# A macaron transformer block on eight cores: five small loads joined into two, and new orders of work on three engines

## The chip, the cores and the metric

The kernel runs on the 8 cores of one Trainium2 chip. Each core has a matrix engine (TensorE, PE in the profile; PEld is its weight load), a vector engine (VectorE, DVE), a scalar engine (ScalarE, ACT), GpSimd (POOL) and SyncE (SP), which here only issues transfers. The engines run their own instruction streams and meet through semaphores. The metric is the device time of the slowest core in microseconds (us). Three runs of the kernel before took 143.94, 144.08 and 144.53 us.

## The reference

Sixteen sequences of 256 tokens with 128 features pass through a feed-forward block, an attention block and the same feed-forward block again.

```python
x = x + 0.5 * ffn(layernorm(x))
x = x + attn(layernorm(x))        # layernorm again inside, with ln_w, ln_b
x = x + 0.5 * ffn(layernorm(x))

# ffn: route each token to 8 of 64 experts, limited to the best 4 of 8 groups
scores = sigmoid(x @ router_w.T)
sfc = scores + correction_bias
# group score = sum of its two best; keep 4 groups; take the 8 best experts of them
tw = scores[top8]; tw = 2.5 * tw / (tw.sum() + 1e-20)
routed = sum over e of combine[:, e] * (relu(x @ up_w[e]) ** 2 @ down_w[e])   # 64 wide each
shared = relu(x @ shared_up_w) ** 2 @ shared_down_w                            # 256 wide

# attn: 16 heads of 8; q and k rotated by angles (theta); weights 1 + s + s*s/2, normalised
```

## The kernel before

Each core holds two sequences (CB = 2) and works on four units: q = 0 and 1 are the first feed-forward block of its two sequences, q = 2 and 3 the second. The attention of the two sequences (u = 0, 1) lies between. All experts are computed for all tokens: shared and routed weights form 34 chunks of 128 hidden columns, taken in pairs, so a unit has 17 steps and the kernel 68. The steps are numbered through, n = 0 to 67. One step is

- **up n** on PE (`pe_up`): two chunks times the transposed input. Steps 0 to 11 use the full-precision weights (L370, here called whole ups), the later ones three matmuls in a split form (L374 to L376), which needs `up_hi` from ACT (`act_high`, "high:k") and `up_lo` from DVE (`dve_low`, "low:k") of the piece k of the weights, and the split input (`xT_hi`, `xT_lo`);
- **relu n** and **square n** on ACT (L383, L388);
- **weigh n** on DVE (L402): times `root`, the routing weights of the unit. Step 0 of unit 0, the shared expert, is weighed with `root_shared`; the first steps of the later units are not weighed;
- **down n** on PE (L417; for unit 3 L420).

Three PSUM banks hold the results of ups, so up n waits for relu n-3. Thirty buffers `r` hold what lies between relu and down.

The routing weights come by a chain: `dve_norm` and `dve_scale` (statistics and inverse deviation of x by tokens, "norm", "scale"), `pe_router`, `act_sigmoid` ("sig"), `dve_route` in six parts ("route:q.part"), `pe_transpose_c` ("ccT"), `act_root` ("root"). For unit 0 the input of the ups comes another way: a transposed copy `first` is loaded, centred with a matmul (`pe_transpose_x`, "xT:0") and `dve_centre`, and the deviation is put into the weights, so that ups can begin before the statistics are there. The first weigh of unit 0 with `root`, and so every down but down 0, waits for root:0. For the other units x by tokens is normalised and transposed on PE against the identity `ident`.

The order of all this is written out by hand. Two tables (`DOWNS_BEFORE`, `SQUARES_BEFORE`) merge downs into ups on PE and squares into relus on ACT; `PE_SIDE`, `ACT_SIDE` and `DVE_SIDE` say at which place of these orders the side jobs stand. Every engine takes its list strictly in order, so a job that waits holds up all behind it.

Loads go out on two queues, SP's and ACT's. Up weights come in five pieces (chunks 0-1, 2-5, 6-13, 14-23, 24-33) of 128 to 640 KB; up 0, 1, 3, 7 and 12 are the first to need a new piece. PE begins with eight matmuls on a constant (`warm_up`) while the first load is on its way.

Of the kernel before, what the change touches and what calls it, by code (L numbers as in the profile page):

```python
# [16 lines left out]
CORES = 8  # L17
# [37 lines left out]
)  # L55
SQUARES_BEFORE = (
# [3 lines left out]
)  # L60
PE_SIDE = {
# [4 lines left out]
}  # L66
ACT_SIDE = {
# [4 lines left out]
}  # L72
DVE_SIDE = {
# [50 lines left out]
ROUTER_IN = (E, E)  # L124
ATTN_IN = (D, 2 * D, D, VW, 1, 1, 1, 1)
ANGLES_IN = (KT, KT, KT, 1)
# [64 lines left out]
def build(nc, x, first_xT, ident_in, router_in, angles_in, attn_in, up_w, down_w, out):  # L191
    with ExitStack() as ctx:
# [3 lines left out]
        def sem(name):  # L196
# [9 lines left out]
        router_b = sb("router_b", [P, sum(ROUTER_IN)])  # L206
        rw, biasB = cut(router_b, ROUTER_IN)
        ident = sb("ident", [P, P])[:]
# [4 lines left out]
        angles_b = sb("angles_b", [P, sum(ANGLES_IN)])  # L213
        pos, base, sign, theta = cut(angles_b, ANGLES_IN)
# [6 lines left out]
        x0 = sb("x0", [P, CB, BS, D])  # L221
# [55 lines left out]
                   ["first", "ident", "x0", "x1", "early", "angles", "attn"]  # L277
# [47 lines left out]
        def x_in(q):  # L325
            return (x0 if q < CB else x2)[:, q % CB]
# [99 lines left out]
        def dve_norm(dve, own, q):  # L426

            ve = nc.vector
            own.ready()
            if q < CB:  # L430
                dve.wait_ge(load_of[f"x{q}"], 16)
            for s in range(BS):
                i = ve.bn_stats(out=stats[:, s], in_=x_in(q)[:, s])
            own.done(i)
            for s in range(BS):
                i = ve.bn_aggr(out=mv[:, s], in_=stats[:, s])
            own.done(i)
            own.last(ve.tensor_scalar(variance[:, q], mv[:, :, 1], EPS, None, ALU.add))
# [50 lines left out]
        def pe_router(pe, q):  # L489
            pe.wait_ge(S["xTf"], q + 1)  # L490
            if q == 0:
                pe.wait_ge(load_of["early"], 16)
# [18 lines left out]
        def pe_shared(pe):  # L511
            pe.wait_ge(S["spread"], 1)
            pe.wait_ge(load_of["ident"], 16)
# [8 lines left out]
        def dve_route(dve, own, q, part):  # L522
# [3 lines left out]
            if part == 0:  # L526

                dve.wait_ge(S["sig"], q + 1)
                if q == 0:
                    dve.wait_ge(load_of["early"], 16)  # L530
# [315 lines left out]
        def pool_angles(pool, own):  # L846
            ve = nc.gpsimd
            q, rest, product = th[:, 1:2], th[:, 2:3], th[:, 4:5]
            pool.wait_ge(load_of["angles"], 16)
# [56 lines left out]
        def _(sp):  # L906
# [5 lines left out]
            load(up_raw, up_w, 0, "up0")  # L912
            load(up_raw, up_w, 1, "up1")
            sp.dma_start(x0[:, 0], x[:, 0]).then_inc(load_of["x0"], 16)
            for k in range(2, len(PIECES)):
                load(up_raw, up_w, k, f"up{k}")
            for k in range(len(PIECES)):
# [8 lines left out]
        def _(act):  # L926
            act.dma_start(router_b[:], router_in).then_inc(load_of["early"], 16)
            act.dma_start(ident, ident_in).then_inc(load_of["ident"], 16)
            act.dma_start(angles_b[:], angles_in).then_inc(load_of["angles"], 16)
# [205 lines left out]
```

## Time and profile before

| | |
|---|---|
| median of three runs | 144.08 us (143.94 to 144.53) |
| the profiled execution's own time | 143.62 us |
| its span on the slowest core, first to last instruction | 141.8 us |
| spans of the eight cores | 140.7 to 141.8 us |
| PE busy | 135.5 us, 96% |
| PEld busy | 127.0 us, 90% |
| DVE busy | 103.5 us, 73% |
| ACT busy | 92.9 us, 66% |
| POOL busy | 8.7 us, 6% |

The profile's own slices (40 of 3.5 us, busy share in tenths) show where the engines are idle:

```profile
PE   7968999899999999999999999999999999999992
DVE  0257895999997999976749689999767586930561
ACT  2287999999289996431099988993010699902950
DMA  4799980000000000000000000000000001000001
GB/s 105 147 308 298 343 302 10 2 0 0 0 0 5 2 0 0 5 0 0 0 0 5 0 2 0 0 5 0 0 0 0 0 9 37 0 0 5 0 0 37
```

PE is below nine tenths only in the first slices and in the last. The loads fill the first six slices. In a row of the timeline a matmul's duration reaches past the start of the next one, since they are pipelined; the distance of starts is what a matmul costs.

### The profile page before, as it was taken

Reading aid. Unit: us, or ns where it says so; the run is one execution under the profiler, and the core shown is the slowest. Engines: PE = TensorE matmul, PEld = TensorE weight load, DVE = VectorE, ACT = ScalarE, POOL = GpSimd, SP = SyncE. Lnnn points to the kernel's source line nnn. Section 1 sums busy time; section 2 is a strip of 40 time slices with the busy share of each in tenths; the row PEclk is TensorE's granted clock in tenths of the full one; section 3 lists DMA queues with packets and bytes.
Section 4 is the critical chain, followed back from the end, with each engine's and each line's share of the span. In section 5 each row is a group of like instructions: output and inputs, shape, how many; then the busy total and the mean of one; then the engine's idle time right before and its main releaser. Section 6 shows DMA issues by size and latency. Waiting matters only on the chain.

```text
span 141.8 us, 2670 instructions; the slowest of 8 cores (140.7 to 141.8 us)
## 1 busy us (share of the span) xinstructions
PE 135.5 (96%) x920; PEld 127.0 (90%) x920; DVE 103.5 (73%) x384; ACT 92.9 (66%) x183; POOL 8.7 (6%) x33
## 2 busy tenths in 40 slices
PE   7968999899999999999999999999999999999992
PEld 7847879788899999998899999999988999999992
DVE  0257895999997999976749689999767586930561
ACT  2287999999289996431099988993010699902950
POOL 0047000009000000000000000000000000000000
PEclk9999999999999999999999999999999999999999
DMA  4799980000000000000000000000000001000001
GB/s 105 147 308 298 343 302 10 2 0 0 0 0 5 2 0 0 5 0 0 0 0 5 0 2 0 0 5 0 0 0 0 0 9 37 0 0 5 0 0 37
DMA packets 2749, 5.77 MB, mean 41 GB/s; under 512 B 432, under 2 KB 1584, under 8 KB 2736
## 3 DMA queue, kind: packets, MB, share of 16 engines
q1 hardware_dynamic: 2160, 5.32, 12.2%
q10 hardware_dynamic: 576, 0.29, 0.8%
q8 instruction: 7, 0.11, 0.4%
q14 instruction: 6, 0.05, 0.1%
HBM read 5.34 MB, written 0.26 MB: 40 GB/s over the span
## 4 chain that ended last, share of the span: by engine, by line
PE 84%; DMA 6%; DVE 5%; issue 1%; SPq 1%; ACT 1%; DVEq 0%
PE banks L417 31%; PE banks L420 11%; PE banks L374 9%; PE banks L376 9%; PE banks L375 9%; DMA up_raw<-up_w 6%; PE banks L799 4%; PE banks L774 4%; DVE up_lo L351 1%; DVE r L402 1%; DVE best_in L533 1%; PE banks L496 1%; PE banks L370 1%; PE banks L678 1%; PE banks L675 1%
## 5 line engine op out<-in xcount | busy, mean ns | idle before, releaser
L383 ACT ACTIVATE r<-banks 128x512 f32<-128x512 f32 x68 | 40.4, 600 | 17.3 <-PE banks L376 14.8
L402 DVE TENSOR_TENSOR r<-r,root 128x512 f32<-128x512 f32 x64 | 40.9, 688 | 11.7 <-ACT r L388 9.0
L417 PE MATMUL banks<-r,down_raw 128*128 128x256 f32 x204 | 48.4, 381 | 0.5 <-DVE r L402 0.5
L388 ACT ACTIVATE r<-r 128x512 f32<-128x512 f32 x68 | 42.9, 641 | 0.7
L417 PEld LDWEIGHTS banks<-r,down_raw 128*128 128x128 f32 x204 | 36.9, 190 | 4.8 <-DVE r L402 0.7
L374 PE MATMUL banks<-xT_hi,up_hi 128*128 128x256 f32 x112 | 35.1, 313 | 0.3 <-DVE up_lo L351 0.3
L376 PE MATMUL banks<-xT_hi,up_lo 128*128 128x256 f32 x112 | 31.3, 279 | 0.0
L375 PE MATMUL banks<-xT_lo,up_hi 128*128 128x256 f32 x112 | 31.3, 279 | 0.0
L374 PEld LDWEIGHTS banks<-xT_hi,up_hi 128*128 128x128 f32 x112 | 21.1, 189 | 1.1 <-issue 0.7
L375 PEld LDWEIGHTS banks<-xT_lo,up_hi 128*128 128x128 f32 x112 | 21.1, 189 | 0.3
L376 PEld LDWEIGHTS banks<-xT_hi,up_lo 128*128 128x128 f32 x112 | 21.0, 188 | 0.0
L420 PE MATMUL banks<-down_raw,r 128*128 128x128 f32 x136 | 15.8, 275 | 0.0
L420 PEld LDWEIGHTS banks<-down_raw,r 128*128 128x128 f32 x136 | 15.5, 192 | 0.0
L370 PE MATMUL banks<-xTf,up_raw 128*128 128x256 f32 x48 | 11.5, 385 | 1.9 <-DMA up_raw<-up_w 1.7
L370 PEld LDWEIGHTS banks<-xTf,up_raw 128*128 128x128 f32 x48 | 8.8, 190 | 3.6 <-ACT r L383 1.7
L822 ACT ACTIVATE attn_room<-banks 128x256 f32<-128x256 f32 x2 | 0.8, 383 | 10.4 <-PE banks L817 10.4
L799 PE MATMUL banks<-up_raw 128*128 128x144 f32 x40 | 5.9, 286 | 0.0
L774 PE MATMUL banks<-va,up_raw 128*128 128x129 f32 x48 | 5.7, 275 | 0.0
L774 PEld LDWEIGHTS banks<-va,up_raw 128*128 128x128 f32 x48 | 5.6, 192 | 0.1
L351 DVE TENSOR_TENSOR up_lo<-up_raw,up_hi 128x1280 fp32r<-128x1280 f32 (+3 forms) x5 | 5.3, 1058 | 0.3
L799 PEld LDWEIGHTS banks<-up_raw 128*128 128x128 f32 x40 | 5.4, 190 | 0.1
L1033 PE MATMUL banks<-means 128*128 128x128 f32 x20 | 4.4, 400 | 1.1 <-DVE means L987 1.1
(146 smaller groups left out, 126.4 us busy)
## 6 DMA issues: line engine op xcount, KB each, us to landing
up_raw<-up_w SPq DMA_DIRECT2D x2, 640.0 KB, 10.3
down_raw<-down_w SPq DMA_DIRECT2D x2, 640.0 KB, 12.5
up_raw<-up_w SPq DMA_DIRECT2D x1, 512.0 KB, 8.4
down_raw<-down_w SPq DMA_DIRECT2D x1, 512.0 KB, 10.4
attn_b<-attn_in SPq DMA_DIRECT2D x1, 330.0 KB, 13.3
up_raw<-up_w SPq DMA_DIRECT2D x1, 256.0 KB, 6.1
down_raw<-down_w SPq DMA_DIRECT2D x1, 256.0 KB, 9.7
out<-x SPq DMA_DIRECT2D x2, 128.0 KB, 1.7
```

The lines of the kernel that those rows point to most:

```text
L351: nc.vector.tensor_tensor(up_lo[:, a:b], up_raw[:, a:b], up_hi[:, a:b].bitcast(F32), ALU.subtract)\
L370: i = nc.tensor.matmul(h, up_raw[:, c], xTf[:, b], start=True, stop=True)
L374: nc.tensor.matmul(h, up_hi[:, c], xT_hi[:, b], start=True, stop=False)
L375: nc.tensor.matmul(h, up_hi[:, c], xT_lo[:, b], start=False, stop=False)
L376: i = nc.tensor.matmul(h, up_lo[:, c], xT_hi[:, b], start=False, stop=True)
L383: nc.scalar.activation(r[:, n % NR], H[n % NH], ACT.Relu).then_inc(S["relu"], 1)
L388: nc.scalar.activation(r[:, n % NR], r[:, n % NR], ACT.Square, scale=0.5 if p == 0 and q else 1.0)\
L402: nc.vector.tensor_tensor(r[:, n % NR], r[:, n % NR], weights, ALU.mult).then_inc(S["weighted"], 1)
L417: i = nc.tensor.matmul(ACC, down_raw[:, c], r[:, n % NR, k], start=c == 0, stop=c == NC - 1)
L420: i = nc.tensor.matmul(SUM[:, s], r[:, n % NR, k, s * P:(s + 1) * P], down_raw[:, c], start=c == 0 and s == 0, stop=c == NC - 1 and s == B ...
L774: i = nc.tensor.matmul(ST[half][:, k], kf[:, STATE[half * (NF // 2) + k], s], va[:, u, s, 0:D + 1], start=(s == 0), stop=(s == BS - 1))
L799: i = nc.tensor.matmul(OUT[:, s], lhs, rmat[:, k], start=(k == 0), stop=(k == NF - 1))
```

## The change

The identity, the router's weights with the bias, the angles and the two x by tokens were five transfers. They become two: `seen_in` (x of the first sequence, router weights, bias; 192 KB) alone on ACT's queue, and `later_in` (x of the second sequence, identity, angles; 216.5 KB) on SP's queue behind the third piece of up weights. The x of the first sequence no longer stands on SP's queue between the second and the third piece. Consumers read the same values from slices of the two bundles and wait on `load_seen` or `load_later`. All five order tables are new. No arithmetic is changed.

```diff
-ROUTER_IN = (E, E)
+SEEN_IN = (BS * D, E, E)
 ATTN_IN = (D, 2 * D, D, VW, 1, 1, 1, 1)
-ANGLES_IN = (KT, KT, KT, 1)
+LATER_IN = (BS * D, P, KT, KT, KT, 1)
...
-        router_b = sb("router_b", [P, sum(ROUTER_IN)])
-        rw, biasB = cut(router_b, ROUTER_IN)
-        ident = sb("ident", [P, P])[:]
+        seen_b = sb("seen_b", [P, sum(SEEN_IN)])
+        x_first, rw, biasB = cut(seen_b, SEEN_IN)
+        later_b = sb("later_b", [P, sum(LATER_IN)])
+        x_second, ident, pos, base, sign, theta = cut(later_b, LATER_IN)
...
             if q < CB:
-                dve.wait_ge(load_of[f"x{q}"], 16)
+                dve.wait_ge(load_of[("seen", "later")[q]], 16)
...
             sp.dma_start(first[:], first_xT).then_inc(load_of["first"], 16)
-            load(up_raw, up_w, 0, "up0")
-            load(up_raw, up_w, 1, "up1")
-            sp.dma_start(x0[:, 0], x[:, 0]).then_inc(load_of["x0"], 16)
-            for k in range(2, len(PIECES)):
+            for k in range(len(PIECES)):
                 load(up_raw, up_w, k, f"up{k}")
+                if k == 2:
+                    sp.dma_start(later_b[:], later_in).then_inc(load_of["later"], 16)
...
-            act.dma_start(router_b[:], router_in).then_inc(load_of["early"], 16)
-            act.dma_start(ident, ident_in).then_inc(load_of["ident"], 16)
-            act.dma_start(angles_b[:], angles_in).then_inc(load_of["angles"], 16)
-            act.dma_start(x0[:, 1], x[:, 1]).then_inc(load_of["x1"], 16)
+            act.dma_start(seen_b[:], seen_in).then_inc(load_of["seen"], 16)
...
 DOWNS_BEFORE = (
-    0, 0, 0, 0, 0, 0, 0, 0, 0, 0, 0, 1, 1, 1, 1, 1, 1, 15, 16, 17, 17, 18, 18, 18, 18, 18, 18, 18,
+    0, 0, 0, 0, 0, 0, 0, 0, 0, 0, 0, 1, 1, 3, 4, 5, 8, 11, 11, 12, 17, 17, 17, 17, 17, 18, 18, 18,
...
```

The last two lines say how many downs stand before each up: before up 13 one in the old order and three in the new, before up 17 fifteen and eleven.

**PE, the first 12 to 13 ups.** Before, from the ninth up (the six matmuls of ups 8 to 10) on; L515 is the transpose for the shared weights, L465 the transpose of the second sequence's x (xT:1), L417 down 0:

```order
L515 MATMUL banks<-ident,spread 128x128 x2
L370 MATMUL banks<-xTf,up_raw 128x256 x6
L465 MATMUL banks<-ident,xn 128x128 x2
L417 MATMUL banks<-r,down_raw 128x256 x2
L370 MATMUL banks<-xTf,up_raw 128x256 x2
L374 MATMUL banks<-xT_hi,up_hi 128x256
L375 MATMUL banks<-xT_lo,up_hi 128x256
L376 MATMUL banks<-xT_hi,up_lo 128x256
```

After, the same place (line numbers are one higher); L586 is ccT:0, the transpose of the routing weights:

```order
L516 MATMUL banks<-later_b,spread 128x128 x2
L371 MATMUL banks<-xTf,up_raw 128x256 x6
L418 MATMUL banks<-r,down_raw 128x256 x2
L586 MATMUL banks<-later_b,cc 128x128 x2
L371 MATMUL banks<-xTf,up_raw 128x256 x2
L375 MATMUL banks<-xT_hi,up_hi 128x256
L376 MATMUL banks<-xT_lo,up_hi 128x256
L377 MATMUL banks<-xT_hi,up_lo 128x256
L375 MATMUL banks<-xT_hi,up_hi 128x256
L376 MATMUL banks<-xT_lo,up_hi 128x256
L377 MATMUL banks<-xT_hi,up_lo 128x256
L418 MATMUL banks<-r,down_raw 128x256 x4
```

ccT:0 now stands before up 11 instead of before up 16, xT:1 has gone back behind up 15, and downs 1 and 2 follow up 12, where five split ups stood in a row.

**DVE, the end of the routing of unit 0.** Before, from the second part of the routing on (L537 to L542 and L545 to L573 are routing; L168 to L452 the scaling of the second sequence; L351 is low:4):

```order
L542 COPY best<-g 128x2x4
L168 SCALAR_TENSOR_TENSOR rstd<-scale_tmp,rstd 128x2
L169 TENSOR_TENSOR scale_tmp<-rstd 128x2
L170 SCALAR_TENSOR_TENSOR scale_tmp<-scale_tmp,variance 128x2
L172 SCALAR_TENSOR_TENSOR rstd<-scale_tmp,rstd 128x2
L452 TENSOR_SCALAR xn<-x,mv,rstd 128x128 x2
L402 TENSOR_TENSOR r<-r,root_shared 128x512
L545 MATCH_REPLACE grest<-best,gsc 128x8 x2
L548 TENSOR_SCALAR gmask<-grest 128x16
L549 TENSOR_TENSOR sfc<-sfc,gmask 128x128
L351 TENSOR_TENSOR up_lo<-up_raw,up_hi 128x1280
L553 MAX top<-sfc 128x8 x2
```

After, from the same instruction on, to the first weighs with `root`:

```order
L557 MATCH_REPLACE comb<-top,sfc 128x64 x2
L560 SCALAR_TENSOR_TENSOR comb<-comb,scores 128x128
L562 TENSOR_REDUCE small<-comb 128x2
L403 TENSOR_TENSOR r<-r,root_shared 128x512
L566 SCALAR_TENSOR_TENSOR small<-small,variance 128x2
L570 RECIPROCAL small<-small 128x2
L574 TENSOR_SCALAR cc<-comb,small 128x128 x2
L352 TENSOR_TENSOR up_lo<-up_raw,up_hi 128x1280
L403 TENSOR_TENSOR r<-r,root 128x512 x2
L434 BN_STATS stats<-later_b 128x6 x2
```

The statistics and the scaling of the second sequence (norm:1, scale:1) and low:4 have moved out of the routing to behind it; weigh 0 alone is left inside.

**PE, the attention of the first sequence.** Before: keys (L675), values (L678) and queries (L662), four downs, an up (the L374 to L376 rows), then the state matmuls (L774):

```order
L675 MATMUL banks<-attn_b,attn_room 128x128 x2
L678 MATMUL banks<-attn_b,attn_room 128x128 x2
L662 MATMUL banks<-attn_room,attn_b 128x256
L417 MATMUL banks<-r,down_raw 128x256 x8
L374 MATMUL banks<-xT_hi,up_hi 128x256
L375 MATMUL banks<-xT_lo,up_hi 128x256
L376 MATMUL banks<-xT_hi,up_lo 128x256
L374 MATMUL banks<-xT_hi,up_hi 128x256
L375 MATMUL banks<-xT_lo,up_hi 128x256
L376 MATMUL banks<-xT_hi,up_lo 128x256
L774 MATMUL banks<-va,up_raw 128x129 x12
```

After:

```order
L676 MATMUL banks<-attn_b,attn_room 128x128 x2
L679 MATMUL banks<-attn_b,attn_room 128x128 x2
L418 MATMUL banks<-r,down_raw 128x256 x2
L663 MATMUL banks<-attn_room,attn_b 128x256
L418 MATMUL banks<-r,down_raw 128x256 x4
L775 MATMUL banks<-va,up_raw 128x129 x12
```

Three downs instead of four and an up now stand between the keys and the state matmuls that need them; on DVE the key features come ahead of the rotation of q instead of behind it.

## Rows read from the trace of the kernel before

**Rows 1.** Spans: the slowest core, first to last instruction, mean granted clock.

```profile
core 6: 141.8 us, clock 0.998
```

**Rows 2.** Stretches: length, busy us of PE PEld DVE ACT POOL, clock, DMA, GB/s.

```profile
11.14:25.22 14.08, 13.28 (x76) 11.63 (x76) 10.91 (x60) 13.05 (x27) 2.40 (x11) 1.00 0.68 233
25.22:139.30 114.08, 114.03 (x806) 108.15 (x806) 88.89 (x309) 74.64 (x149) 3.84 (x7) 1.00 0.01 2
139.30:141.80 2.50, 0.00 (x0) 0.00 (x0) 0.42 (x1) 0.00 (x0) 0.00 (x0) 0.90 0.16 52
```

**Rows 3.** Chain that ended last, its early part: start us, us, what.

```profile
2.59 8.42 DMA up_raw<-up_w
...
19.21 1.41 DVE up_lo L351
...
23.80 0.23 PE banks L585 x2
24.06 0.39 ACT root L590
...
25.22 8.90 PE banks L417 x40
```

**Rows 4.** The chain further on.

```profile
34.52 3.51 PE banks L417 x16
...
51.46 0.45 PE banks L678 x4
...
56.50 2.68 PE banks L774 x24
...
129.66 0.12 PE banks L374
...
133.07 0.12 PE banks L376
```

**Rows 5.** Timeline of PE: start, us, what, idle before and its releaser.

```profile
4.63 0.67 PE L459 MATMUL banks<-first,means 128*128 128x256 f32 x2
...
11.14 4.56 PE L370 MATMUL banks<-xTf,up_raw 128*128 128x256 f32 x20 [1.37 <-DMA up_raw<-up_w]
```

**Rows 6.** Transfers: issuing queue, count, KB each, median us from issue to landing.

```profile
up_raw<-up_w SPq DMA_DIRECT2D x1, 512.0 KB, 8.4
...
first<-first_xT SPq DMA_DIRECT2D x1, 128.0 KB, 2.9
...
router_b<-router_in ACTq DMA_DIRECT2D x1, 64.0 KB, 3.1
```

**Rows 7.** Stretches of 1 us, as rows 2; the last two are DMA share, GB/s.

```profile
3.00:4.00 1.00, 1.00 (x7) 1.00 (x7) 0.00 (x0) 0.99 (x2) 0.00 (x0) 1.00 0.88 123
...
7.00:8.00 1.00, 0.66 (x6) 0.52 (x5) 0.00 (x0) 0.88 (x2) 0.00 (x0) 1.00 0.94 329
```

**Rows 8.** Timeline of DVE.

```profile
5.44 0.43 DVE L472 TENSOR_TENSOR xTf<-banks,first 128x256 f32<-128x256 f32 x1 [4.44 <-PE banks L459]
...
8.54 0.49 DVE L433 BATCH_NORM_STATS2 stats<-x 128x6 f32<-128x128 f32 x2 [1.77 <-DMA x<-x]
...
11.32 0.36 DVE L448 TENSOR_SCALAR spread<-inverse 128x256 f32<-128x256 f32 x1
...
13.38 0.29 DVE L531 TENSOR_TENSOR sfc<-scores,router_b 128x128 f32<-128x128 f32 x1 [0.82 <-ACT scores L505]
...
24.48 3.70 DVE L402 TENSOR_TENSOR r<-r,root 128x512 f32<-128x512 f32 x6 [1.52 <-ACT root L590]
...
51.57 0.69 DVE L695 TENSOR_TENSOR attn_room<-banks,tab_k 128x512 f32<-128x512 f32 x1
...
54.70 1.09 DVE L732 SCALAR_TENSOR_TENSOR up_raw<-up_raw 128x256 f32<-128x256 f32 x3
```

**Rows 9.** Timeline of ACT: two relus, and high:4.

```profile
14.86 1.06 ACT L383 ACTIVATE r<-banks 128x512 f32<-128x512 f32 x2
...
16.71 1.27 ACT L346 ACTIVATE up_hi<-up_raw 128x1280 fp32r<-128x1280 f32 x1
```

More of the change, by code:

```diff
@@ L188, in cut, with build @@
     return [bundle[:, int(b - n):int(b)] for b, n in zip(ends, widths)]
-def build(nc, x, first_xT, ident_in, router_in, angles_in, attn_in, up_w, down_w, out):
+def build(nc, first_xT, seen_in, later_in, attn_in, up_w, down_w, out):
     with ExitStack() as ctx:
@@ L212, in build @@
         wkv = wkv.rearrange("p (w d) -> p w d", w=2)
-        angles_b = sb("angles_b", [P, sum(ANGLES_IN)])
-        pos, base, sign, theta = cut(angles_b, ANGLES_IN)
         turns = sb("turns", [P, KT])
@@ L218, in build @@
         warm = sb("warm", [P, 1])
-        x0 = sb("x0", [P, CB, BS, D])
         x1 = sb("x1", [P, CB, BS, D])
@@ L276, in build @@
         load_of = {n: sem(f"load_{n}") for n in
-                   ["first", "ident", "x0", "x1", "early", "angles", "attn"]
+                   ["first", "seen", "later", "attn"]
                    + [f"up{k}" for k in range(len(PIECES))] + [f"down{k}" for k in range(len(PIECES))]}
@@ L325, in x_in @@
         def x_in(q):
-            return (x0 if q < CB else x2)[:, q % CB]
+            return (x_first, x_second)[q].rearrange("p (s d) -> p s d", s=BS) if q < CB else x2[:, q - CB]
         def x_out(q):
@@ L491, in pe_router @@
             if q == 0:
-                pe.wait_ge(load_of["early"], 16)
+                pe.wait_ge(load_of["seen"], 16)
             if q == 1:
@@ L512, in pe_shared @@
             pe.wait_ge(S["spread"], 1)
-            pe.wait_ge(load_of["ident"], 16)
+            pe.wait_ge(load_of["later"], 16)
             for s in range(BS):
@@ L529, in dve_route @@
                 if q == 0:
-                    dve.wait_ge(load_of["early"], 16)
+                    dve.wait_ge(load_of["seen"], 16)
                 own.done(ve.tensor_tensor(m, sc, bc(biasB, 1, [P, BS, E]), ALU.add))
@@ L848, in pool_angles @@
             q, rest, product = th[:, 1:2], th[:, 2:3], th[:, 4:5]
-            pool.wait_ge(load_of["angles"], 16)
+            pool.wait_ge(load_of["later"], 16)
             own.done(ve.tensor_scalar(q, theta, 1.0 / 220.0, None, ALU.mult))
@@ L1114 @@
     arrays = {
-        "ident_in": ident,
-        "router_in": join(given["router_w"].T, np.tile(given["correction_bias"], (P, 1))),
-        "angles_in": join(angles, np.tile(given["theta"].reshape(1, 1), (P, 1))),
-        "attn_in": join(given["w_q"], w_k, w_v, given["w_o"], mask,
+"attn_in": join(given["w_q"], w_k, w_v, given["w_o"], mask,
                         column(given["ln_w"]), column(given["ln_b"]), column(used), column(1 - used)),
@@ L1122 @@
     }
-    x = given["x"].reshape(CORES, CB, BS, P, D).transpose(0, 3, 1, 2, 4)
-    first = given["x"].reshape(CORES, CB, T, D)[:, 0].transpose(0, 2, 1)
-    maps = [{"x": c(x[i]), "first_xT": c(first[i]), **arrays} for i in range(CORES)]
+    x = given["x"].reshape(CORES, CB, BS, P, D).transpose(0, 1, 3, 2, 4).reshape(CORES, CB, P, BS * D)
+    first_xT = given["x"].reshape(CORES, CB, T, D)[:, 0].transpose(0, 2, 1)
+    router = join(given["router_w"].T, np.tile(given["correction_bias"], (P, 1)))
+    angles = join(angles, np.tile(given["theta"].reshape(1, 1), (P, 1)))
+    maps = [{"first_xT": c(first_xT[i]), "seen_in": join(x[i, 0], router), "later_in": join(x[i, 1], ident, angles),
+             **arrays} for i in range(CORES)]
     nc = _bacc.Bacc("TRN2", target_bir_lowering=False, num_devices=CORES)
```

46 rows, old and new, of tables (ACT_SIDE, DOWNS_BEFORE, DVE_SIDE, PE_SIDE) are left out of this document.

## The prediction, made before the changed kernel was timed

> **What bounds the kernel now.** First the spans: the slowest core takes 141.8 us at a granted clock of 0.998, and all eight lie within 1.1 us, so this core can stand for the chip [rows 1]. Then the stretches: from 25.22 to 139.30 us PE is busy 114.03 of 114.08 us [rows 2]. No other engine is near that there (DVE 88.89, ACT 74.64), and the clock is full. Behind 139.30 come only the last residual and the store, 2.5 us that the change doesn't touch. So from 25.22 on PE's own work sets the end. The work is the same before and after: the same 68 ups and 68 downs and the same transposes. The change can gain only what PE loses before 25.22, and lose only by making PE wait behind it.
>
> Then the chain of waits, for what PE loses: up 3 waits for the third weight piece, a transfer issued at 2.59 that took 8.42 us; later the chain passes through `up_lo` of the last piece (19.21, 1.41 us) and root:0 (24.06, 0.39), and only then does the run of ten downs begin [rows 3]. The timeline of PE shows up 3 starting at 11.14 after 1.37 us of idleness [rows 5].
>
> **Prices.** A down, and a whole up too (both four recorded matmuls of 256 columns): 16 records in 3.51 us are 0.88 us a step. A split up: five of them run from 129.66 to 133.19, 0.71 each [rows 4]. A pair of transposes 0.23 [rows 3]. A weigh in a run: six in 3.70 us, 0.62 [rows 8]. A relu or square in a run: 0.53 [rows 9].
>
> **What PE loses before 25.22, beside the wait for the piece.** Between 11.14 and 25.22 PE does ups 3 to 11 and down 0 (10 x 0.88 = 8.8), split ups 12 to 16 (3.5) and three pairs of transposes (0.7): 13.0 of 14.08 us. The busy figure there, 13.28 [rows 2], hides some of the wait, since recorded matmuls reach over short gaps. Lost: 1.1 us. The run of ten downs takes 8.90 where 8.8 would do: 0.1. Together 1.2 us that an order with enough ready downs could give back.
>
> **Part 1, the loads.** The x of the first sequence was ready for DVE at 8.54, after 1.77 us of idleness; DVE had finished `xTf` at 5.87 [rows 8]. Now x comes at the head of ACT's queue with the router's weights, 192 KB. A 64 KB transfer there landed after 3.1 us and 128 KB on SP's after 2.9 [rows 6]; even at the poorest rate, 123 GB/s [rows 7], the 128 KB more than before at this place take 1.1 us, so it lands by about 5. DVE then begins at 5.87: 2.7 us earlier. The third weight piece had 1432 KB in and ahead of it or beside it on the two queues, and now has 1216. At 329 GB/s, the rate of a stretch with mostly weights [rows 7], 216 KB are 0.7 us; the piece is also issued 0.43 us earlier, and the small rows that moved only 123 GB/s at a share of 0.88 are fewer. I take 0.9 us: up 3 at 10.2. Bounds: 0.4 (only the earlier issue counts) and 1.8 (the stretch from 3 to 6 us, in which the page's slices show about 147 GB/s, would run at the rate of weights). Between up 2 and up 3 the router's matmuls now fill part of the wait; before they filled the wait for the second piece. Both are free.
>
> The rest of the bundle (second x, identity, angles) now lands behind the third piece, near 11. Its first user is the transpose for the shared weights behind up 7, near 14.5, so it costs nothing; if it were not there by then, PE would stop with all ups behind it.
>
> A rule of the Trainium skill speaks against this part. In the rows ACT's first transfer was 64 KB and `first` beside it landed 2.9 us after its issue [rows 6]. "DMA: Bandwidth & Descriptors", section "Queues, rings and completion order", says that each DMA engine takes turns between the queues that have work for it, so the 192 KB now beside `first` slow it even though they are on another queue. By that `first` would come up to 64 KB later, 0.5 us at the rate of the row, at 4.2 instead of 3.6; PE's centring matmul starts at 4.63, behind the warm-up and not behind the load [rows 5], so the sum stays by the one and by the other, with 0.4 us to spare.
>
> **Part 2, root:0 earlier.** Norm to spread took from 8.54 to 11.68 [rows 8], 3.14 us: now 5.87 to 9.0. The sigmoid waits for spread, in ACT's list now behind relu 2 (up 2 ends near 8.6): DVE's routing starts near 10.2 instead of 13.38 [rows 8]. Before, 9.6 us passed from there to the last routing instruction; out of these go norm:1's and scale:1's share (2.1) and low:4 (1.4), leaving 6.1, plus 0.5 in which weigh 0 waits for the shared weights, which PE can't transpose before up 7. So the routing weights are ready near 16.9. PE reaches ccT:0 at 10.2 + 8 ups (7.0) + down 0 (0.9) + a transpose (0.2) = 18.3, without a wait, and root:0 is done near 19.0 instead of 24.45 [rows 3].
>
> **Part 3, does PE find work?** Up 11 wants relu 8, which stands behind high:4 (1.27 us [rows 9]); I get 18.1 for it against 18.5 on PE. Up 12 wants low:4, 19.1 against 19.4. From root:0 on DVE has to do weighs 1 to 6 (3.7), norm:1 and scale:1 (3.1) and low:0 (0.4) until down 6: 19.1 + 7.2 = 26.3. PE arrives there after ups 3 to 11 (7.9), downs 0 to 5 (5.3), four split ups (2.8) and three transposes (0.7): 10.2 + 16.7 = 26.9. Down 16, the last before the acc of unit 0, wants weigh 16: ten more weighs, three lows and splits (2.3) and half of the routing of unit 1 (3.1) after 26.3, 37.9; PE is there at 26.9 + 8.8 + four ups 2.8 + router 0.4 = 38.9. Nowhere a wait, but margins of 0.3 to 1 us, on an engine that has no pause from 10 to 40 us. So the 1.2 us come back; for margins that don't hold, also at the rotary tables and in the attention, I take off 0.2, an estimate between 0 (all hold) and 1.5 (DVE's list 5% longer than my prices over the 20 us, 1.0, and half a microsecond in the attention).
>
> **Sum.** 0.9 + 1.2 - 0.2 = 1.9 us. Against the profiled execution's own 143.62 that is 141.7; the median of the runs shown is 0.46 higher, so 142.2 us.
>
> **Rivals.**
> 1. *DVE becomes the bound of the first 40 us.* For it: the margins above, and DVE without a pause. Against it: its prices come from rows with the same neighbours. 1.0 us less than forecast: 143.2.
> 2. *The third piece doesn't land earlier.* For it: 8.42 us for a transfer that is far behind its bytes says that something other than bytes counts. Then up 3 moves only by the issue, 0.4: 142.7.
> 3. *Slower: the state matmuls of the attention wait.* Before, 4.6 us lay between the values (end 51.91) and the state matmuls (56.50), of which DVE used from 51.57 to 55.79 [rows 4, 8]. Now three downs and the queries lie there, 3.1 us. If DVE's keys took the same 4.2 us, PE would stop 1.1 us, and once more by as much at the output matmuls behind, which want DVE's query features, and again with the second sequence: 3 to 4 us, time 145.5. It decides once keys take over 3.1. Against it: the rotation of q (1.5 us) now stands behind the key features, so that 2.7 are left.
> 4. *Faster: small transfers cost more than their bytes.* The row says 123 GB/s at a share of 0.88 while router and identity are under way, against 329 later [rows 7]. Without them the piece could land 1.8 us earlier; PE is then at down 6 at 26.0, DVE at 26.3, so 0.3 of it is lost again: 2.5 us, 141.6. The Trainium skill has the same rule: "DMA: Bandwidth & Descriptors", section "Bandwidth", calls transfers under 64 KB dominated by descriptors and gives 0.95 us for 64 KB; the trace agrees in kind.
>
> **How the numbers follow.** Forecast 0.5, rival 1 0.18, rival 2 0.1, rival 3 0.08, rival 4 0.14. Within 0.5% means above 143.4 and below 144.8: half of rival 1 with its spread and a little of the others, 0.13. Slower by more: 0.07. Faster by more: 0.80. The range goes from 141.0 (rival 4, with the poorer half of the spread of runs) to 143.7 (rival 1 with half a microsecond lost in the attention).
>
> **What would show it.** In the changed profile: the idle note before the statistics of the first x gone and its start at about 5.9; up 3's start near 10.2; root near 18.6; no idle time of PE behind 11 us at the downs (L418); the span near 139.9. Wrong, if PE idles before downs 3 to 16 waiting for the weighs, if the state matmuls (L775) wait for DVE, or if `first` lands after 4.6 and shifts everything.

## The result and the profile after

Six runs of each kernel, taken in turn: 142.21 us for the changed kernel (142.01 to 142.46) and 144.22 for the one before (143.85 to 145.76). The ratio is 0.985, 95% interval 0.980 to 0.989: 1.5% faster, 2.0 us. The forecast was 142.2 us.

In many of the runs used further down some cores were held at a granted clock of about 0.83, and those run times are left out, as are all cores below 0.99 from the mean spans and the dense runs. The profiled execution of the changed kernel, 142.46 us, is the longest of the six.

| | before | after |
|---|---|---|
| span of the slowest core | 141.8 us (core 6) | 140.6 us (core 7) |
| spans of the eight cores | 140.7 to 141.8 | 139.0 to 140.6 |
| PE busy | 135.5 us, 96% | 134.5 us, 96% |
| DVE busy | 103.5 us, 73% | 103.7 us, 74% |
| start of up 3, all eight cores, mean | 9.90 to 11.14, 10.52 | 9.46 to 11.17, 10.10 |
| from the start of up 3 to the start of the last residual | 128.15 to 128.23, one core 128.59 | 126.89 to 126.92 |

The last two rows are worked out from the timelines of PE and DVE, core by core. They split the gain in two: what comes ahead of up 3 and what comes behind it. The second part is the same on all cores to some hundredths of a microsecond, but for one core of before. The first is not.

The spans after, of the slowest and of the fastest core:

```profile
core 5: 139.0 us, clock 1.000
...
core 7: 140.6 us, clock 1.000
```

The stretches of the slowest core, cut as in [rows 2], at the start of up 3, at down 4 and at the last residual:

```profile
11.17:25.00 13.83, 13.83 (x76) 12.31 (x76) 12.11 (x60) 12.91 (x27) 5.02 (x20) 1.00 0.74 246
25.00:138.07 113.07, 112.97 (x810) 107.31 (x808) 87.91 (x308) 76.58 (x152) 2.94 (x7) 1.00 0.01 2
138.07:140.60 2.53, 0.00 (x0) 0.00 (x0) 0.42 (x1) 0.00 (x0) 0.00 (x0) 0.99 0.15 52
```

In the first row the first two numbers are equal: PE has no pause left between up 3 and 25 us, where 0.8 of 14.08 us were idle before. DVE's wait of 1.52 us for root [rows 8] is gone too, and its busy time in this row went from 10.91 to 12.11. The cuts do not part the same work: before 25.22 stand ups 3 to 16 and down 0, before 25.00 ups 3 to 14 and downs 0 to 3, which is 14.0 us by the prediction's prices instead of 13.0. So 1.0 us more is done in 0.25 less, and that is why the second row is 1.0 shorter although PE was busy in it before as well.

The timeline of PE on this core, from the warm-up to up 7:

```profile
4.35 0.60 PE L460 MATMUL banks<-first,means 128*128 128x256 f32 x2
...
5.74 1.10 PE L371 MATMUL banks<-xTf,up_raw 128*128 128x256 f32 x4 [0.35 <-DMA up_raw<-up_w]
8.95 1.99 PE L371 MATMUL banks<-xTf,up_raw 128*128 128x256 f32 x8 [2.11 <-DMA up_raw<-up_w]
10.78 0.55 PE L497 MATMUL banks<-seen_b,xTf 128*128 128x64 f32 x4
11.17 4.54 PE L371 MATMUL banks<-xTf,up_raw 128*128 128x256 f32 x20
```

The long wait now stands before up 1, not before up 3. The chain of waits says the same; beside it the transfers:

```profile
1.64 7.27 DMA up_raw<-up_w
...
8.95 1.99 PE banks L371 x8
```

```profile
up_raw<-up_w SPq DMA_DIRECT2D x1, 512.0 KB, 8.3
...
up_raw<-up_w SPq DMA_DIRECT2D x1, 256.0 KB, 7.3
...
later_b<-later_in SPq DMA_DIRECT2D x1, 216.5 KB, 9.1
seen_b<-seen_in ACTq DMA_DIRECT2D x1, 192.0 KB, 3.7
```

The 256 KB of the second piece landed 7.3 us after their issue on this core. On the other seven they took 3.7 to 6.5. So this one core had the changed kernel's orders but nothing of its loads: its up 3 starts at 11.17, where the slowest core of before has 11.14 [rows 5].

DVE, the part that answers to [rows 8]:

```profile
5.09 0.42 DVE L473 TENSOR_TENSOR xTf<-banks,first 128x256 f32<-128x256 f32 x1 [4.09 <-PE banks L460]
5.43 0.47 DVE L434 BATCH_NORM_STATS2 stats<-seen_b 128x6 f32<-128x128 f32 x2
...
8.20 0.29 DVE L449 TENSOR_SCALAR spread<-inverse 128x256 f32<-128x256 f32 x1
11.05 0.43 DVE L487 TENSOR_TENSOR xT_lo<-xTf,xT_hi 128x256 fp32r<-128x256 f32 x1 [2.56 <-ACT xT_hi L478]
12.07 0.31 DVE L532 TENSOR_TENSOR sfc<-scores,seen_b 128x128 f32<-128x128 f32 x1 [0.60 <-ACT scores L506]
```

The statistics follow `xTf` with no idle note; the 1.77 us of before are gone. DVE is done at 8.5 and then waits itself, for ACT, whose `xT_hi` stands behind relu 1, and relu 1 behind the late piece.

### The profile page after: what moved, and what is told of

The parts are those of the page before. It is cut to its first block, busy times and chain, and to the rows that moved or that the text cites. A ratio compares the mean times of both kernels' runs of the same rounds, so it can differ in the third digit from the quotient of the medians.

```text
span 140.6 us, 2667 instructions; the slowest of 8 cores (139.0 to 140.6 us)
## 1 busy us (share of the span) xinstructions
PE 134.5 (96%) x920; PEld 126.4 (90%) x920; DVE 103.7 (74%) x384; ACT 92.6 (66%) x183; POOL 8.3 (6%) x33
## 4 chain that ended last, share of the span: by engine, by line
PE 92%; DMA 5%; SPq 1%; DVE 0%; issue 0%
PE banks L418 31%; PE banks L421 11%; PE banks L375 9%; PE banks L377 9%; PE banks L376 9%; PE banks L371 7%; DMA up_raw<-up_w 5%; PE banks L800 4%; PE banks L775 4%; PE banks L497 1%; PE banks L676 1%; PE banks L828 1%; PE banks L679 1%; PE banks L586 1%; PE banks L663 1%; PE banks L466 0%
## 5 line engine op out<-in xcount | busy, mean ns | idle before, releaser
L384 ACT ACTIVATE r<-banks 128x512 f32<-128x512 f32 x68 | 39.7, 597 | 22.1 <-PE banks L377 14.7
L418 PE MATMUL banks<-r,down_raw 128*128 128x256 f32 x204 | 49.7, 380 | 0.0
L389 ACT ACTIVATE r<-r 128x512 f32<-128x512 f32 x68 | 40.8, 630 | 0.2
L418 PEld LDWEIGHTS banks<-r,down_raw 128*128 128x128 f32 x204 | 36.3, 190 | 3.6
L375 PE MATMUL banks<-xT_hi,up_hi 128*128 128x256 f32 x112 | 36.7, 328 | 0.0
L376 PE MATMUL banks<-xT_lo,up_hi 128*128 128x256 f32 x112 | 31.3, 279 | 0.0
L376 PEld LDWEIGHTS banks<-xT_lo,up_hi 128*128 128x128 f32 x112 | 21.1, 189 | 0.5
L1030 PEld LDWEIGHTS banks<-means 128*128 128x128 f32 x20 | 3.9, 289 | 1.1 <-DVE means L984 1.1
```

The source lines that it names most:

```text
L375: nc.tensor.matmul(h, up_hi[:, c], xT_hi[:, b], start=True, stop=False)
L376: nc.tensor.matmul(h, up_hi[:, c], xT_lo[:, b], start=False, stop=False)
L384: nc.scalar.activation(r[:, n % NR], H[n % NH], ACT.Relu).then_inc(S["relu"], 1)
L389: nc.scalar.activation(r[:, n % NR], r[:, n % NR], ACT.Square, scale=0.5 if p == 0 and q else 1.0)\
L418: i = nc.tensor.matmul(ACC, down_raw[:, c], r[:, n % NR, k], start=c == 0, stop=c == NC - 1)
L1030: nc.tensor.matmul(ACC[:, 0:P], means[:], means[:], start=True, stop=True)
```

## The experiments

Some kernels have one run time or none; so a mean span is given beside it, over all the cores that count in all runs of a kernel. "The dense run" below is the time from the start of up 3 to the start of the last residual. The last column is the mean span of the kernel before, run on the same chip in the same batch.

| kernel | up 3 starts, mean of 8 | dense run | mean span | before, beside it |
|---|---|---|---|---|
| before | 10.52 | 128.2 | | |
| after | 10.10 | 126.9 | | |
| loads only | 10.09 (the 4 cores with a wait before it) | 128.2 | 140.88 | 141.36 |
| orders only | 10.28 | 126.95 to 127.8 | 140.54 | 141.36 |
| third piece split, first time | 9.56 | 126.9 | 139.05 (6 cores) | 141.36 |
| five warm-up matmuls | 10.02 | 126.9 | 139.73 | 141.36 |
| after, again | 9.69 | 126.9 | 139.32 | 141.30 |
| split and five | 9.71 | 126.9 | 139.45 | 141.30 |
| scaling inside the routing | 9.75 | 129.2 to 130.3 | 141.92 | 141.30 |
| keys late | 9.73 | 128.2 to 128.3 | 140.65 | 141.30 |
| third piece split | 9.65 | 126.9 to 127.6 | 139.15 | 141.67 |
| after, third time | 10.42 | 126.9 | 139.78 | 141.67 |
| DVE padded | 10.13 | 127.55 | 140.32 | 141.67 |
| `seen` on SP's queue | 10.41 | 126.9 | 139.93 | 141.67 |

**The loads alone (e1_loads_only).** The changed kernel with all five tables of before.

```diff
-DOWNS_BEFORE = ( 0, ... 1, 1, 3, 4, 5, 8, 11, 11, 12, 17, ...
+DOWNS_BEFORE = ( 0, ... 1, 1, 1, 1, 1, 1, 15, 16, 17, 17, 18, ...
```

> The two joined loads, with all five order tables of the kernel before. Main theory (the joined loads and the orders give separate gains: the loads move the start of up 3, the orders take away what PE loses behind it): up 3 starts at about 10.1 us in the mean of the cores (10.5 before), and from there to the last residual 128.2 us pass as before, because the sigmoid still stands behind relu 3 in ACT's list and norm:1, scale:1 and low:4 are still inside the routing. Time 143.4 to 143.8, 0.3 to 0.6 us below the kernel before. Rival (what counts is the x by tokens that comes early; the orders only follow it): most of the 2 us is there already, about 142.5, and 127 us from up 3 on.

Measured: 143.11 us in a single run, where 143.4 to 143.8 was expected; mean span 140.88, 0.48 below before. The dense run is 128.2 to 128.3 on each of four cores, as before, although DVE had its statistics early. Waits of PE on core 4 (line: releaser, us in total, times, longest):

```profile
PE banks L371 <- DMA up_raw<-up_w: 0.7, 1, 0.7
PE banks L418 <- DVE r L403: 0.5, 1, 0.5
PE banks L375 <- DVE up_lo L352: 0.3, 1, 0.3
```

The last two are the waits that the kernel before has at these places too. An early x is worth nothing behind up 3 as long as root stands in the list where it stood.

**The orders alone (e2_orders_only).** The kernel before with the five new tables.

```diff
-ROUTER_IN = (E, E)
...
+            sp.dma_start(x0[:, 0], x[:, 0]).then_inc(load_of["x0"], 16)
+            for k in range(2, len(PIECES)):
```

(that is, the loads of before put back into the changed kernel)

> The new order tables, with the seven loads of the kernel before. Main theory: up 3 starts at about 10.5 as before; the sigmoid now stands ahead of square 0 in ACT's list and waits for spread until 11.7, so routing begins near 12.3, 1.1 us earlier than before and not 3; PE loses 0.2 to 0.7 of the 1.3 us again before downs 3 to 16; 127.1 to 127.6 us from up 3 on, time 143.1 to 143.5. Rival (the orders can't work without the early x): PE stops at ccT:0 or down 1 for over a microsecond, time 144 or more.

Measured: 143.27 us (7 runs), ratio 0.9948 (0.9912 to 0.9985); mean span 0.82 below before. The dense run is 126.95 and 127.05 on two cores, 127.41 and 127.79 on two more. On the two longer ones ACT's sigmoid waits 1.56 and 1.89 us for DVE's spread, 0.82 on the core with 126.95, and the relus behind it come late. With 127.79 a wait of PE for a relu is noted behind up 3, in the timeline of PE on core 1:

```profile
10.78 2.83 PE L370 MATMUL banks<-xTf,up_raw 128*128 128x256 f32 x12 [0.43 <-DMA up_raw<-up_w]
...
14.07 2.14 PE L370 MATMUL banks<-xTf,up_raw 128*128 128x256 f32 x8 [0.46 <-ACT r L383]
```

So the new tables give up to 1.3 us, and with a late x some cores lose up to 0.9 of it. Alone the loads are worth 0.5 and the orders 0.8; together they gave 2.0 and 1.9 us of mean span where before and after ran on the same chip (the rows "after, again" and "third time"). Each makes the other worth more.

**A shorter first wait (e3_third_split, g1_third_split).** The third piece is sent as two, chunks 6 and 7 first.

```diff
+                if k == 2:
+                    sp.dma_start(up_raw[:, 6:8], up_w[:, 6:8]).then_inc(load_of["up2a"], 16)
+                    sp.dma_start(up_raw[:, 8:14], up_w[:, 8:14]).then_inc(load_of["up2"], 16)
```

> The changed kernel, but the third piece of the up weights (chunks 6 to 13, 512 KB) goes out as two transfers, chunks 6-7 (128 KB) and 8-13, each with its own semaphore; up 3 waits for the small one, up 4 for the other. Main theory (the third piece bounds some cores, the second piece others, and the slowest core is mostly one where the second piece is late): up 3 no longer waits for a transfer on any core where up 2 was on time, its mean start goes from 10.1 to about 9.7, but the slowest core gains little: 141.9 to 142.3. Rival (the third piece bounds the slowest core too): 0.7 us less, 141.5. Other rival (another transfer costs the queue its issue time and delays all behind): no gain or 142.5.

> The changed kernel with its third weight piece (chunks 6 to 13, 512 KB) sent as two transfers, chunks 6 and 7 (128 KB) and then 8 to 13 (384 KB); up 3 waits for the first of them only. The same kernel has been looked at once before, with few undisturbed cores (mean span 139.05). If what is ahead of up 3 sets the start of the dense run, up 3 starts at 9.2 to 9.8 us on every core and the mean span of undisturbed cores is 0.2 to 0.5 us below that of the changed kernel run beside it, and the slowest core gains more, since the spread of the starts (9.5 to 11.2 in the changed kernel) closes. Rival: the second piece, whose landing scatters from 3.7 to 7.3 us after its issue, sets the start in both kernels; then the difference is under 0.1 us.

Measured the first time: up 3 at 9.23 to 9.84 on all eight cores, the dense run 126.87 on two; no run time came of it. The second time up 3 started at 9.26 to 10.26, outside the bound of 9.8 on three cores: the second piece had taken 6.1 to 6.4 us there. One of them, core 3:

```profile
7.80 1.99 PE L375 MATMUL banks<-xTf,up_raw 128*128 128x256 f32 x8 [0.66 <-DMA up_raw<-up_w]
9.63 0.55 PE L501 MATMUL banks<-seen_b,xTf 128*128 128x64 f32 x4
10.02 1.30 PE L375 MATMUL banks<-xTf,up_raw 128*128 128x256 f32 x5
```

Behind the router's matmuls up 3 starts with no wait, so there the second piece is the bound and not the third. On core 6 the wait had moved behind up 3: PE waited 0.5 us for the 384 KB of the third piece's rest, 8.3 us after their issue, and the dense run took 127.62. The kernel still ran in 141.43 us (141.15, 141.43, 141.55) beside 142.13 and 142.14 of the changed kernel and a median of 144.5 of the one before: ratio to before 0.9795 (0.9745 to 0.9844), against 0.9847 (0.9784 to 0.9909). The intervals overlap; the mean span, 0.6 us lower on 44 and 49 cores of one chip, is the firmer sign. It is the best version run.

**A shorter warm-up (e4_warm5, f2_split_warm5).** Five constant matmuls instead of eight; the second kernel has the split as well.

```diff
-WARM_UP, WARM_MORE = 8, 2
+WARM_UP, WARM_MORE = 5, 2
```

> The changed kernel with five matmuls of warm-up instead of eight ahead of the centring matmul. In the changed kernel's trace the centring starts at 4.63 us on six of eight cores, behind the warm-up, while first had landed at 3.3 to 4.3. Main theory: up 0 starts 0.4 to 0.8 us earlier, but up 1 and up 3 then wait for their pieces, so that the mean start of up 3 moves by 0.2 or less and the slowest core not at all: 142.0 to 142.3. Rival (the warm-up bounds the start): 0.5 us less, 141.7. Other rival: with less work in its first 4 us the matrix engine starts slower and the first ups take more than 0.88 us: 142.5 or more.

> The changed kernel with the third piece of up weights in two transfers and with five matmuls of warm-up instead of eight. With the first of these alone up 3 started at 9.2 to 9.8 us on all eight cores (mean 9.56), instead of 9.5 to 11.2 (mean 10.10). Main theory (with the third piece out of the way, up 3 follows up 0, and up 0 follows the warm-up): up 3 at 8.8 to 9.5, mean 9.2; DVE's list still keeps 126.9 us behind it, or loses 0.3 of it where up 3 comes before 9.0; time 141.2 to 141.6. Rival (the second piece then is late on some core): the slowest core stays near 10, 141.9. Rival (DVE's margins are used up): 127.5 us from up 3 on, 142.1.

Measured: 142.76 us in one run, mean span 139.73; with the split 139.45, where the changed kernel beside it had 139.32. No gain from starting the ups earlier. PE's timeline of the kernel with five, on core 3:

```profile
4.27 1.22 PE L460 MATMUL banks<-first,means 128*128 128x256 f32 x2 [0.72 <-DMA first<-first_xT]
5.29 1.06 PE L1030 MATMUL banks<-means 128*128 128x128 f32 x4
6.14 4.88 PE L371 MATMUL banks<-xTf,up_raw 128*128 128x256 f32 x12
```

and on core 2:

```profile
3.58 1.22 PE L460 MATMUL banks<-first,means 128*128 128x256 f32 x2
4.59 1.06 PE L1030 MATMUL banks<-means 128*128 128x128 f32 x4
5.45 3.65 PE L371 MATMUL banks<-xTf,up_raw 128*128 128x256 f32 x12
```

The centring takes 1.0 us from start to start, against 0.43 in the changed kernel's row at 4.35 and up to 0.85 on its other cores, and the twelve records of ups 0 to 2 take 4.7 and 3.5 us, against 2.7 where they run through at full pace (core 5 of the changed kernel, 6.38 to 9.07). No wait is noted in them. On five of the eight cores what the earlier start brought was lost so, to slower matmuls; on the other three PE waited for the second or third piece instead.

**The changed kernel again (f1_after_again, g2_after_reference).**

> The changed kernel once more, as the reference for the next kernels on the same chip. Both theories: 142.0 to 142.5, and 126.9 us from up 3 to the last residual on every undisturbed core.

> The changed kernel itself, as the reference for the three kernels run beside it. From up 3 to the last residual 126.9 us on each undisturbed core; the start of up 3 between 9.0 and 11.2; mean span of undisturbed cores 139.3 to 139.8 us.

Measured: up 3 at 9.03 to 10.20 in the one profile and 9.56 to 10.95 in the other, the dense run 126.88 to 127.01 (a core at a clock of 0.988 took 128.56); 142.13 and 142.14 us in two runs. The dense run holds; the start of up 3 moves from profile to profile by as much as the loads were to bring.

**The scaling inside the routing (f3_scale_inside).** Part 2 undone on DVE: norm:1 ahead of the routing and scale:1 in it.

```diff
-    0: "centre:0 norm:0 scale:0.0 scale:0.1 split:0 route:0.0 route:0.1 route:0.2 ...
-    1: "route:0.5 low:4", 3: "norm:1", 4: "scale:1.0", 5: "scale:1.1", 6: "low:0", ...
+    0: "centre:0 norm:0 scale:0.0 scale:0.1 split:0 norm:1 route:0.0 scale:1.0 route:0.1 scale:1.1 route:0.2 ...
+    1: "route:0.5 low:4", 6: "low:0", ...
```

> The changed kernel, but on DVE norm:1 stands ahead of the routing of unit 0 again and scale:1 inside it, as in the kernel before; PE's and ACT's orders are the new ones. Main theory (DVE's order alone is worth little, since norm:1 fits into the time in which DVE waits for the sigmoid, and scale:1's 2.1 us cost about 0.9 us of margin at ccT:0): the routing weights are ready 1.5 to 2.1 us later, PE waits 0.3 to 0.9 us at ccT:0 or behind, 127.2 to 127.8 us from up 3 on, time 142.5 to 143.0. Rival (taking them out of the routing was the whole of the gain by order): 128.2 us, 143.5.

Measured: mean span 141.92, 2.6 above the changed kernel beside it and 0.6 above the one before. The dense run is 2.3 to 3.4 us longer. DVE's timeline on core 4:

```profile
10.86 0.49 DVE L434 BATCH_NORM_STATS2 stats<-later_b 128x6 f32<-128x128 f32 x2 [1.02 <-DMA later_b<-later_in]
...
19.26 0.15 DVE L566 SCALAR_TENSOR_TENSOR small<-small,variance 128x2 f32<-128x2 f32 x1
```

and PE's:

```profile
19.40 0.91 PE L418 MATMUL banks<-r,down_raw 128*128 128x256 f32 x3 [2.01 <-DVE r L403]
```

I expected a far smaller loss. Two things were missed: norm:1 now stops the whole list until `later` lands, and weigh 0, which stands behind the routing's fifth part, is late with it. PE stops 2.0 us at down 0, ahead of root. In the changed kernel the routing begins 0.6 us behind the start of the sigmoid; here the sigmoid starts at 9.84 and the routing at 11.87, so norm:1 with its wait costs it 1.4 us. scale:1 costs 2.2 more up to weigh 0 (6.8 us instead of 4.6 from the row of `sfc` on). The run doesn't show what one without the other would cost. The landing of `later` now sets the end: on cores 5, 4 and 6 norm:1 starts at 10.66, 10.86 and 11.12, and the last residual starts at 139.33, 139.52 and 139.80, while up 3 starts at 9.02, 10.03 and 10.63. No other step that was undone cost as much.

**Query rotation ahead of the key features (f4_keys_late).** The order that before had on DVE, in the changed kernel, first sequence only.

```diff
-    ... 22: "k:0 kf:0 q:0",
+    ... 22: "k:0 q:0 kf:0",
```

> The changed kernel, but in the attention of the first sequence DVE rotates q before it makes the key features, as the kernel before did. In the changed kernel's trace the key features end 0.5 us before the state matmuls begin; the rotation takes 1.5 us. Main theory (the margin rule of the prediction's third rival): the state matmuls wait 1.0 us for DVE, nothing behind them does, since DVE is then ahead with q; 127.9 us from up 3 on, time 143.2. Rival (PE's queue hides it or DVE's times shift): under 0.3 us. Other rival: the wait comes back at the output matmuls: 2 us or more, 144.2.

Measured: mean span 140.65, 1.3 above the changed kernel beside it; the dense run 128.2 to 128.3. PE's timeline on core 4:

```profile
53.48 2.92 PE L775 MATMUL banks<-va,up_raw 128*128 128x129 f32 x24 [1.35 <-issue]
```

and DVE's:

```profile
52.29 1.09 DVE L733 SCALAR_TENSOR_TENSOR up_raw<-up_raw 128x256 f32<-128x256 f32 x3
```

PE's note names no releaser, but it starts 0.1 us behind the end of the key features on DVE (53.38). In the changed kernel's first profile, on core 7, where up 3 starts 1.0 us later, the same features end at 52.48 (51.39 and 1.09) and the state matmuls start at 52.84 without a note. DVE and, below it, PE:

```profile
51.39 1.09 DVE L733 SCALAR_TENSOR_TENSOR up_raw<-up_raw 128x256 f32<-128x256 f32 x3
```

```profile
52.84 2.85 PE L775 MATMUL banks<-va,up_raw 128*128 128x129 f32 x24
```

Counted from the start of the two downs ahead of them, the state matmuls follow after 3.25 us here and after 1.73 in the changed kernel: 1.5 us are lost, of which the note shows 1.35. The dense run is 1.3 longer, so about 0.2 comes back behind, and nothing is added.

**How much room DVE has (g3_dve_pad).** Two additions that nothing uses, behind weigh 5.

```diff
-    ... 5: "scale:1.1", 6: "low:0", ...
+    ... 5: "scale:1.1", 6: "pad:2 low:0", ...
```

> The changed kernel with two additions of 128x512 put into DVE's list ahead of low:0, behind weigh 5, some 1.25 us that nothing uses. It measures how much room DVE has in the new orders. In the changed kernel weigh 6 is done about 0.9 us before PE reaches down 6. If that margin is all there is, PE waits about 0.35 us for r there (and perhaps 0.1 to 0.2 more at down 16), and up 3 to the last residual takes 127.2 to 127.5 us instead of 126.9. Rival 'DVE is the bound of the first 40 us': every added microsecond shows in full, 128.1. Rival 'DVE has room': 126.9 again.

Measured: 142.72 us (3 runs) beside 142.13 and 142.14; the dense run 127.53 to 127.62 on all eight cores, 0.65 longer. DVE's timeline on core 0:

```profile
24.39 1.29 DVE L992 TENSOR_TENSOR pad<-seen_b 128x512 f32<-128x512 f32 x2
25.59 0.42 DVE L353 TENSOR_TENSOR up_lo<-up_raw,up_hi 128x256 fp32r<-128x256 f32 x1
25.93 1.29 DVE L404 TENSOR_TENSOR r<-r,root 128x512 f32<-128x512 f32 x2
```

and PE's:

```profile
25.27 1.03 PE L419 MATMUL banks<-r,down_raw 128*128 128x256 f32 x4
26.67 1.99 PE L419 MATMUL banks<-r,down_raw 128*128 128x256 f32 x8 [0.38 <-DVE r L404]
```

Of 1.2 us put in (24.39 to 25.59) 0.5 show at down 6 (1.40 from start to start, less 0.88 for a down). The room there is 0.7 us. Another 0.1 is lost behind it.

**`seen` behind `first` (g4_seen_sp).** One queue instead of two for the first transfers.

```diff
             sp.dma_start(first[:], first_xT).then_inc(load_of["first"], 16)
+            sp.dma_start(seen_b[:], seen_in).then_inc(load_of["seen"], 16)
...
-            act.dma_start(seen_b[:], seen_in).then_inc(load_of["seen"], 16)
```

> The changed kernel with the 192 KB of the first x and the router's weights issued on SP's queue behind the 128 KB of the transposed x, instead of on ACT's queue beside it. If two queues share the transfer engines by turns, the transposed x lands sooner, 2.2 to 2.8 us after its issue instead of 2.6 to 4.2, and never makes PE wait; the joined x lands at 4.5 to 5.5 instead of 3.6 to 5.0. The weight pieces are issued 0.43 us later each, up 3 starts 0.2 to 0.5 us later on the mean. Rival: the landing of the transposed x is set by its own fixed latency; then it lands after 2.9 as before and only the later issue of the pieces is left, +0.2 to +0.4 us on the span.

Measured: 142.42 us (4 runs), mean span 139.93 against 139.78. On the core of the profile, issue to landing:

```profile
seen_b<-seen_in SPq DMA_DIRECT2D x1, 192.0 KB, 3.8
first<-first_xT SPq DMA_DIRECT2D x1, 128.0 KB, 2.6
```

Over the eight cores `first` took 2.0 to 2.8 us (mean 2.3), against 2.5 to 4.2 (3.3) in the changed kernel beside it. The mean start of up 3 did not move (10.41 and 10.42), where 0.2 to 0.5 us of loss were expected. PE never waited for `first`, but the pieces came 0.4 us later by their issue. The times don't part the two kernels.

## Why the prediction was right, and where it was not

**The bound.** That only the time before 25 us could be gained held. PE is busy 112.97 of 113.07 us behind it. With the new tables and the new loads the dense run was 126.8 to 127.1 wherever no wait was noted behind up 3, but for one core of 127.36 (core 4 of the split kernel). Its missing time lies in short gaps that no note shows: ups 3 to 7 took 4.63 us there instead of 4.37, and up 12 started 0.98 behind up 11 instead of 0.75, just behind the end of low:4.

**Part 1, up 3 at 10.2 instead of 11.14, 0.9 us.** This step missed. On the slowest core of the profile it gave nothing (11.17), on the mean of eight cores 0.42; over the two profiles with the loads of before the mean start is 10.40, over the six with those of after and an undivided third piece 9.97, 0.43 apart. The means of single profiles of the changed kernel itself go from 9.69 to 10.42, so this 0.4 is rough. Three things were wrong.

- The term that was mis-sized is the 0.7 us for 216 KB fewer. The third piece is issued at 2.10 instead of 2.59. From issue to landing it took 7.7 us on the mean of the two profiles with the loads of before and 7.6 in the six with those of after. So the earlier issue came through, 0.49, and the fewer bytes brought about 0.1.
- Ups 1 and 2 were taken to end near 8.6; but the second piece can be the late one, 3.7 to 7.3 us from issue to landing on the eight cores of one execution, and then up 3 stands behind ups 1 and 2, whatever the third piece does. Which piece is late changes: in the changed kernel's first profile core 7 waited for the second, and in its third profile up 3 started within 0.2 us of the landing of the third on all eight cores.
- The start of up 3 on one core was taken for all: 11.14 was the latest of eight.

The mean gain equals the poorer bound given, 0.4, and mostly for the reason given there, the earlier issue. Why a transfer of 256 KB takes 4 us on one core and 7 on another in the same execution is open; no run told the causes apart.

**The x of the first sequence.** It was to land by about 5 and DVE to begin behind `xTf`, at 5.9. DVE did so, with no wait, at 5.43 on core 7, where the centring began early.

**The rule on queues.** `first` landed 2.4 to 2.9 us after its issue on the eight cores of before (mean 2.6), 2.6 to 4.2 in the changed kernel (3.2) and 2.0 to 2.8 (2.3) once its neighbour was put behind it on the same queue. So traffic on another queue slows it, and 192 KB beside it instead of 64 by 0.6 on the mean. This is the direction of the Trainium skill, "DMA: Bandwidth & Descriptors", section "Queues, rings and completion order", which says that each DMA engine takes turns between queues with work; the 0.5 worked out in the prediction agrees with the trace. The cover of 0.4 us mostly held: in the profile of the changed kernel only core 5 waited for `first`, 0.17 us.

**Part 2, root:0.** Forecast: done near 19.0, from up 3 at 10.2. On core 7 ccT:0 ran at 19.21 and root at 19.63, done at 20.0, 8.8 us behind up 3 as forecast (18.3 - 10.2 = 8.1 to ccT:0, measured 8.04). This distance is PE's own work. DVE had the routing weights at 18.20, 1.0 us before ccT:0, with 1.4 forecast (16.9 and 18.3), so PE did not wait.

**Part 3, 1.2 us back and 0.2 off.** Measured 1.29 us, and nothing off. Every wait of PE behind up 3 is gone. The margin at down 6, put at 0.6, measured 0.7 by the padding. The one at up 12, put at 0.3, is thinner: on core 7 low:4 ends at 20.03 and up 12 starts at 20.18.

**The total.** 1.9 us were forecast for the run time and 2.0 measured. In parts: 1.0 forecast behind up 3 and 1.29 found, 0.9 forecast ahead of it and 0.43 found on the mean of the profiles, which makes 1.7. By the mean spans, 2.0 and 1.9 us in two batches, 0.6 to 0.7 would lie outside the dense run; the two ways of counting differ by no more than the spread of the starts. Either way the total is closer than its parts because the two errors have opposite signs, and that it came within 0.1 us is luck. The span near 139.9 that was to show it was 140.6 in the profile: from one profiled execution to the other only 1.2 us were gained.

**The rivals.** Rival 1 (DVE as the bound) is out: 0.7 us of room. But with 0.65 us lost for 1.2 added it is the next bound. Rival 2 (the third piece earlier only by its issue, 0.4 us) is nearly what happened to that piece, 0.49 by the issue and about 0.1 under way; the late second piece it did not have. Its total of 142.7 failed, as the orders gave more. Rival 3 (state matmuls) didn't occur, but its mechanism was real: with the key features late in the first sequence PE stopped for 1.35 us, against 1.1 forecast for the wait. That the loss would repeat at the output matmuls, as the rival said, did not show: 1.3 us in all. Rival 4 (small transfers dear, up 3 at 9.3) is refused by the mean start of 9.97 and by the 0.1 us that the third piece gained under way.

## What to carry to other kernels

Work out a head of a kernel for each transfer that may be late, not only for the one that was late on the profiled core, and read the start of the first bound stretch on all cores: here one number (start of up 3) moved by 1.7 us among cores of one execution, and the other (the dense run behind it) by 0.03. Put a side job that waits for a load behind the chain that others wait for. Change loads and orders together: here the early input brought nothing behind up 3 while the list still held its consumer back. To know how much room an engine off the path has, add a known piece of work and see how much comes out.

## What was not expected of the hardware

- Transfers of one size, issued at the same place, landed very unevenly among the cores of one execution: 256 KB in 3.7 to 7.3 us, and in the two later profiles of the same kernel 3.7 to 6.3 and 4.0 to 6.7. Which core had the longest changed: core 7, then core 4 twice, core 0 with the split.
- The first matmuls can run at about half pace, with the granted clock at 1.00 in the row of the stretch (that column's upper level, 2.4 GHz). On core 3 with five warm-up matmuls, after a pause of 0.72 us at 3.5 us, ups 0 to 2 took 4.7 us instead of 2.7. In the kernel with the split and five they took 4.7 and 4.4 us on two cores, after pauses of 0.45 and 0.74; but a third core with a pause of 0.65 took 3.3, and one with 0.43 in the first kernel 2.7, so the pause alone does not decide it. Row of the stretch on core 3, 6 to 11 us:

```profile
6.00:11.00 5.00, 5.00 (x16) 4.05 (x16) 2.76 (x17) 1.50 (x3) 0.00 (x0) 1.00 0.88 249
```

The Trainium skill, "TensorE: Matmul & The Clock Gate", Part 1 "The HAM clock gate", says that the array stands at 1.2 GHz until it has been busy, and then goes to 2.4. The distances of starts, 0.39 us on core 3 and 0.22 at full pace, fit these two levels roughly; the clock column of this trace shows only 1.00 here, so for the first microseconds the distance of starts is to be read and not the clock.
